# New SBUF addresses for the operands of TensorE in a gated graph network (fp32, three steps)

## The chip, the cores and the metric

The kernel runs on one core of a Trainium2 chip. The metric is the device time of one execution in microseconds (us), the median over several runs.

## The reference

16 graphs have 512 nodes each with 256 features, in x. One adjacency matrix of 512 x 512 serves all of them. Three times, the state h is updated by gates; then x is added and the sum is normalised over the features:

```python
h = x
for _ in range(3):
    a = adj @ h                               # a_in and a_out, the same matrix twice
    av = concatenate([a, a], axis=-1)
    z = sigmoid(av @ w3.T + b3 + h @ u3.T + bu3)
    r = sigmoid(av @ w4.T + b4 + h @ u3.T + bu3)
    hv = tanh(av @ w5.T + b5 + (r * h) @ u5.T + bu5)
    h = (1 - z) * h + z * hv
out = layernorm(x + h)
```

As both halves of `av` are the same, the kernel adds the two halves of w3, w4 and w5 once, at the start.

## The kernel before

**Work.** Each product is made of three matmuls in fp32r, so that it has nearly the precision of fp32: a number is split into a high part (a cast to fp32r) and a low part (the number minus its high part), and `product` (lines 406 to 410) computes w_hi x m_hi, w_hi x m_lo and w_lo x m_hi into one bank of PSUM:

```python
nc.tensor.matmul(bank[:, :], w_hi, m_hi, start=first, stop=False)   # L408
nc.tensor.matmul(bank[:, :], w_hi, m_lo, start=False, stop=False)   # L409
return nc.tensor.matmul(bank[:, :], w_lo, m_hi, start=False, stop=last)   # L410
```

The first operand is stationary (128 x 128, loaded into the array by an LDWEIGHTS of its own), the second is moving (128 partitions x 512 columns, 2048 bytes of each partition). While a matmul streams its moving operand, the stationary operand of the next one is loaded. The profile names a matmul as bank<-moving,stationary.

**Order.** The 16 graphs are worked on in eight pairs. A pair has two slots and three steps, so six units k, alternating between the slots; the slot is k % 2. There are 48 units in all, and TensorE's order in a unit is written out by hand (`pair` in the TensorE block):

- u3: 12 matmuls, moving hT_hi and hT_lo of the slot, stationary tiles of u3T (both shared by r and z);
- w4, w3, w5: 12 each, moving aT_hi and aT_lo, stationary tiles of w4T, w3T, w5T;
- u5: 12, moving rh_hi and rh_lo (r times h), stationary tiles of u5T;
- the adjacency product of the next unit: 24, moving rows of adjT_hi and adjT_lo, stationary tiles of nat_hi and nat_lo of that unit's slot (the state with nodes on the partitions).

That is 84 matmuls a unit and 4032 in all. A stationary tile is 512 bytes of each partition, and the tiles of a matrix lie 512 or 1024 bytes apart.

**The other engines.** ScalarE casts the high parts (aT_hi at L542, hT_hi at L526, rh_hi at L594, nat_hi at L598) and computes the gates; VectorE makes the low parts (aT_lo at L656, hT_lo at L651, rh_lo at L850, nat_lo at L859), adds, multiplies and transposes in blocks. The SP queue moves the transposed state from h_blocks to nat, loads x and stores the output. At the start TensorE transposes adj and the weights (L444), from which the high and low parts are made. Each engine waits on semaphores, for instance w4 on a_lo_ready, u5 on rh_lo_ready and the adjacency product on nat_lo_ready. The last unit has a tail of its own on GpSimd and VectorE.

**SBUF.** `sb(name, shape, dt)` takes the next free bytes of every partition in the order of the calls; 16512 bytes below are taken. A start is rounded up to a multiple of 32 bytes. The calls stand at the head of the kernel, in lines 109 to 151.

Of the kernel before, what the change touches and what calls it, by code (L numbers as in the profile page):

```python
# [52 lines left out]
def gated_graph_steps_kernel(nc: bass.Bass, x, adj, w3_w, w3_b, u3_w, u3_b, w4_w, w4_b,  # L53
                             w5_w, w5_b, u5_w, u5_b, out):
    F32 = mybir.dt.float32
    F32R = mybir.dt.float32r
# [3 lines left out]
    P = 128  # L60
    B, N, D = x.shape
    STEPS = 3
    SLOTS = 2
    PAIRS = B // SLOTS
    UNITS = STEPS * SLOTS
    NT = N // P
    DT = D // P
    HALVES = 2
# [32 lines left out]
    with ctx:  # L101
        def sb(name, shape, dt=F32):
            return ctx.enter_context(nc.sbuf_tensor(name, shape, dt))

        def sem(name):
            return ctx.enter_context(nc.semaphore(name))


        adjT_hi = sb("adjT_hi", [P, NT, N], F32R)
        adjT_lo = sb("adjT_lo", [P, NT, N], F32R)  # L110
        WEIGHTS = ("u3", "w4", "w3", "w5", "u5")
        wT_hi = {w: sb(f"{w}T_hi", [P, DT, D], F32R) for w in WEIGHTS}
        wT_lo = {w: sb(f"{w}T_lo", [P, DT, D], F32R) for w in WEIGHTS}
        BIASES = ("w3", "w4", "w5", "u3", "u5")
        bias_in = sb("bias_in", [P, len(BIASES), DT])
        bias = sb("bias", [P, 3, DT])
        ident = sb("ident", [P, P])
        minus_half = sb("minus_half", [P, NT])
        table_scratch = sb("table_scratch", [P, 1])


        x_in = [sb(f"x_in{s}", [P, NT, D]) for s in range(SLOTS)]
        x_mixed = [sb(f"x_mixed{s}", [P, NT, D]) for s in range(SLOTS)]
        x_res = [sb(f"x_res{s}", [P, NT, D]) for s in range(SLOTS)]
        x_blocks = [sb(f"x_blocks{s}", [P, NT * D]) for s in range(SLOTS)]
        h_blocks = [sb(f"h_blocks{s}", [P, NT * D]) for s in range(SLOTS)]
        nat = [sb(f"nat{s}", [P, NT * D]) for s in range(SLOTS)]
        nat_hi = [sb(f"nat_hi{s}", [P, NT * D], F32R) for s in range(SLOTS)]
        nat_lo = [sb(f"nat_lo{s}", [P, NT * D], F32R) for s in range(SLOTS)]
        hT = [sb(f"hT{s}", [P, DT, N]) for s in range(SLOTS)]  # L130
        hT_hi = [sb(f"hT_hi{s}", [P, DT, N], F32R) for s in range(SLOTS)]
        hT_lo = [sb(f"hT_lo{s}", [P, DT, N], F32R) for s in range(SLOTS)]
        y = [sb(f"y{s}", [P, NT, D]) for s in range(SLOTS)]
        stats = [sb(f"stats{s}", [P, NT, 6]) for s in range(SLOTS)]
        moments = [sb(f"moments{s}", [P, NT, 2]) for s in range(SLOTS)]
        var_eps = [sb(f"var_eps{s}", [P, NT]) for s in range(SLOTS)]
        rstd = [sb(f"rstd{s}", [P, NT]) for s in range(SLOTS)]
        minus_mean = sb("minus_mean", [P, NT])
        last_stats = sb("last_stats", [P, NT, HALVES, 6])


        aT_hi = sb("aT_hi", [P, DT, N], F32R)
        aT_lo = sb("aT_lo", [P, DT, N], F32R)
        u_sb = sb("u_sb", [P, DT, N])
        r_sb = sb("r_sb", [P, DT, N])
        z_sb = sb("z_sb", [P, DT, N])
        v_sb = sb("v_sb", [P, DT, N])
        rh = sb("rh", [P, DT, N])
        rh_hi = sb("rh_hi", [P, DT, N], F32R)
        rh_lo = sb("rh_lo", [P, DT, N], F32R)  # L150
        change = sb("change", [P, DT, N])


        old_product = x_mixed[1][:, :, :].rearrange("p (d t) i -> p d (t i)", d=DT)
# [26 lines left out]
        adj_loaded = [sem(f"adj_loaded{j}") for j in range(HALVES)]  # L181
        w_loaded = {w: sem(f"{w}_loaded") for w in WEIGHTS}
        bias_loaded = sem("bias_loaded")
# [445 lines left out]
        def _(dve):  # L629
# [7 lines left out]
            def transpose_x(p, s):  # L637


                dve.wait_ge(x_mixed_loaded[s], 16 * p + 16)  # L640
                for d in range(DT):
                    nc.vector.transpose(
                        x_blocks[s][:, :].rearrange("p (a d r t) -> p d a t r", a=QUADS, d=DT, t=NT)[:, d],
                        x_mixed[s][:, :, :].rearrange("p t (d i a) -> p d a t i", d=DT, a=QUADS)[:, d],
                    ).then_inc(x_blocks_ready, 1)
# [43 lines left out]

            dve.wait_ge(bias_loaded, 16 * len(BIASES))  # L690
            for i, (a, b) in enumerate((("w3", "u3"), ("w4", "u3"), ("w5", "u5"))):
                nc.vector.tensor_tensor(bias[:, i, :], bias_in[:, BIASES.index(a), :],
                                        bias_in[:, BIASES.index(b), :], ALU.add).then_inc(bias_ready, 1)
            transpose_x(0, 1)
# [214 lines left out]
```

## Time and profile before

| | |
|---|---|
| three timed runs | 955.45 us median (955.29 to 958.05) |
| span of the profiled execution | 953.1 us |
| the timed median over that span | 2.3 us more |
| TensorE matmuls | 4098, busy 937.3 us |
| VectorE | busy 817.3 us |
| ScalarE | busy 472.2 us |
| mean granted TensorE clock | 0.993 |

The span runs from the first to the last instruction of one profiled execution. Busy shares of TensorE say that a matmul was under way; matmuls overlap, so the duration of one (some 0.39 us) is longer than the distance between the starts of two (some 0.23 us). PE stands for TensorE's matmuls, DVE for VectorE, ACT for ScalarE, POOL for GpSimd.

### The profile page before, as it was taken

The numbers are of one execution on the slowest core, as the hardware profiler recorded it, in microseconds if no ns is written. First come the engines' busy times: TensorE is split into PE (matmuls) and PEld (weight loads), VectorE is DVE, ScalarE is ACT, GpSimd is POOL, SyncE is SP. The second block draws the span as 40 slices with busy tenths as digits, with TensorE's granted clock in tenths as the row PEclk, the third lists the DMA queues.
The fourth block names the chain that finished last, engine by engine and source line by source line (L and its number), as shares of the span: only waits on it lengthen the run. The fifth ranks groups of instructions, "written<-read, shape, count | busy, mean of one in ns | idle before, by whom it ended". The sixth has DMA issues, their size and how long they took to land.

```text
span 953.1 us, 11675 instructions
## 1 busy us (share of the span) xinstructions
PE 937.3 (98%) x4098; PEld 766.0 (80%) x4098; DVE 817.3 (86%) x1366; ACT 472.2 (50%) x794; POOL 31.0 (3%) x37
## 2 busy tenths in 40 slices
PE   8999999999999999999999999999999999999994
PEld 7888888888888888888888888888888888888883
DVE  6878799888998889978898888988889888898877
ACT  5544555455544554455445554555445544554443
POOL 1000000000000000000000000000000000000005
PEclk9999999999999999999999999999999999999997
DMA  6321232223222321233113411242113321231111
GB/s 201 87 66 45 58 75 88 67 69 80 48 88 66 103 51 44 88 88 88 44 44 99 120 46 44 46 130 89 44 44 82 116 66 44 64 92 44 45 33 56
DMA packets 67360, 68.90 MB, mean 72 GB/s; under 512 B 5264, under 2 KB 62608, under 8 KB 67344
## 3 DMA queue, kind: packets, MB, share of 16 engines
q1 hardware_dynamic: 67184, 68.70, 26.4%
q8 instruction: 8, 0.13, 0.1%
q14 instruction: 8, 0.07, 0.0%
q0 software_dynamic: 160, 0.01, 0.0%
HBM read 19.40 MB, written 8.39 MB: 29 GB/s over the span
## 4 chain that ended last, share of the span: by engine, by line
PE 97%; POOL 1%; DMA 1%; issue 1%; DVE 1%; ACT 0%; POOLq 0%; SPq 0%; DVEq 0%
PE bank L409 32%; PE bank L408 32%; PE bank L410 32%; DMA adj_in<-in_adj_dram 1%; PE bank L444 0%; POOL hT L399 0%; POOL x_mixed L396 0%; DVE rh_lo L850 0%; POOL rstd L384 0%; DVE y L822 0%; POOLq L101 0%; DVE bank L842 0%; ACT z_sb L602 0%; ACT r_sb L590 0%; DVE rh L846 0%
## 5 line engine op out<-in xcount | busy, mean ns | idle before, releaser
L542 ACT CAST aT_hi<-bank 128x512 fp32r<-128x512 f32 x96 | 56.5, 588 | 206.3 <-PE bank L410 206.3
L409 PE MATMUL bank<-adjT_lo,nat_hi 128*128 128x512 f32 x384 | 153.2, 399 | 0.0
L408 PE MATMUL bank<-adjT_hi,nat_hi 128*128 128x512 f32 x384 | 151.4, 394 | 0.0
L410 PE MATMUL bank<-adjT_hi,nat_lo 128*128 128x512 f32 x384 | 150.5, 392 | 0.0
L842 DVE TENSOR_TENSOR bank<-bank,u_sb 128x512 f32<-128x512 f32 x96 | 67.2, 700 | 87.7 <-PE bank L410 85.3
L570 ACT ACTIVATE v_sb<-bank,bias 128x512 f32<-128x512 f32 x96 | 66.3, 690 | 80.5 <-PE bank L410 80.5
L723 DVE STREAM_TRANSPOSE h_blocks<-hT 128x512 f32<-128x512 f32 x94 | 102.9, 1095 | 0.0
L577 ACT COPY u_sb<-bank 128x512 f32<-128x512 f32 x96 | 56.4, 588 | 76.2 <-PE bank L410 76.2
L590 ACT ACTIVATE r_sb<-bank,bias 128x512 f32<-128x512 f32 x96 | 66.2, 690 | 55.5 <-DVE bank L842 55.4
L408 PEld LDWEIGHTS bank<-adjT_hi,nat_hi 128*128 128x128 f32 x384 | 72.1, 188 | 18.3
L410 PEld LDWEIGHTS bank<-adjT_hi,nat_lo 128*128 128x128 f32 x384 | 72.1, 188 | 17.2
L409 PEld LDWEIGHTS bank<-adjT_lo,nat_hi 128*128 128x128 f32 x384 | 72.1, 188 | 16.8
L602 ACT ACTIVATE z_sb<-bank,bias 128x512 f32<-128x512 f32 x96 | 61.8, 691 | 33.3 <-DVE bank L854 33.3
L408 PE MATMUL bank<-hT_hi,u3T_hi 128*128 128x512 f32 x192 | 76.6, 399 | 0.0
L410 PE MATMUL bank<-hT_hi,u3T_lo 128*128 128x512 f32 x192 | 76.0, 396 | 0.0
L409 PE MATMUL bank<-hT_lo,u3T_hi 128*128 128x512 f32 x192 | 75.8, 395 | 0.0
L410 PE MATMUL bank<-rh_hi,u5T_lo 128*128 128x512 f32 x192 | 75.1, 391 | 0.0
L408 PE MATMUL bank<-aT_hi,w4T_hi 128*128 128x512 f32 x192 | 74.7, 389 | 0.0
L410 PE MATMUL bank<-aT_hi,w4T_lo 128*128 128x512 f32 x192 | 74.7, 389 | 0.0
L408 PE MATMUL bank<-aT_hi,w3T_hi 128*128 128x512 f32 x192 | 74.7, 389 | 0.0
L409 PE MATMUL bank<-aT_lo,w3T_hi 128*128 128x512 f32 x192 | 74.7, 389 | 0.0
L410 PE MATMUL bank<-aT_hi,w3T_lo 128*128 128x512 f32 x192 | 74.7, 389 | 0.0
(99 smaller groups left out, 1919.1 us busy)
## 6 DMA issues: line engine op xcount, KB each, us to landing
nat<-h_blocks SPq DMA_DIRECT2D x188, 128.0 KB, 2.7
x_in<-in_x_dram SPq DMA_DIRECT2D x16, 512.0 KB, 4.2
x_res<-x_in SPq DMA_DIRECT2D x16, 512.0 KB, 3.8
x_mixed<-in_x_dram SPq DMA_DIRECT2D x15, 512.0 KB, 4.1
hT<-x_blocks SPq DMA_DIRECT2D x60, 128.0 KB, 2.8
out_dram<-y SPq DMA_DIRECT2D x15, 512.0 KB, 4.9
adj_in<-in_adj_dram SPq DMA_DIRECT2D x2, 512.0 KB, 5.0
change<-in_L_gnn_u_w_dram SPq DMA_DIRECT2D x2, 256.0 KB, 7.9
```

The costliest lines, as they stand in the source:

```text
L408: nc.tensor.matmul(bank[:, :], w_hi, m_hi, start=first, stop=False)
L409: nc.tensor.matmul(bank[:, :], w_hi, m_lo, start=False, stop=False)
L410: return nc.tensor.matmul(bank[:, :], w_lo, m_hi, start=False, stop=last)
L542: nc.scalar.copy(aT_hi[:, j, :], ra_bank[j][:, :]).then_inc(a_hi_ready, 1)
L570: nc.scalar.activation(v_sb[:, j, :], v_bank[j][:, :], ACT.Tanh, bias=bias[:, 2, j:j + 1]).then_inc(v_ready, 1)
L577: nc.scalar.copy(u_sb[:, j, :], u_bank[j][:, :]).then_inc(u_copied, 1)
L590: nc.scalar.activation(r_sb[:, j, :], ra_bank[j][:, :], ACT.Sigmoid, bias=bias[:, 1, j:j + 1]).then_inc(r_ready, 1)
L602: nc.scalar.activation(z_sb[:, j, :], z_bank[j][:, :], ACT.Sigmoid, bias=bias[:, 0, j:j + 1]).then_inc(z_ready, 1)
L723: nc.vector.transpose(h_blocks[s][:, :].rearrange("p (b t d i) -> p d b t i", b=QUADS, t=NT, d=DT)[:, j], hT[s][:, j, :].rearrange("p (t j ...
L842: nc.vector.tensor_tensor(ra_bank[j][:, :], ra_bank[j][:, :], u_sb[:, j, :], ALU.add).then_inc(r_summed, 1)
```

## The change

The buffers in SBUF are declared in another order, with a filler ahead of them, and nine small ones share two tiles. No instruction, wait or DMA is added, removed or reordered; the shapes stay as they are.

```diff
+        ROW = 2048
+        RESERVED = 16512
+        sb("to_row", [P, (-RESERVED % ROW) // 4])
         adjT_hi = sb("adjT_hi", [P, NT, N], F32R)
         adjT_lo = sb("adjT_lo", [P, NT, N], F32R)
-        wT_hi = {w: sb(f"{w}T_hi", [P, DT, D], F32R) for w in WEIGHTS}
-        wT_lo = {w: sb(f"{w}T_lo", [P, DT, D], F32R) for w in WEIGHTS}
-        bias_in = sb("bias_in", [P, len(BIASES), DT])
-        bias = sb("bias", [P, 3, DT])
-        ident = sb("ident", [P, P])
-        minus_half = sb("minus_half", [P, NT])
-        table_scratch = sb("table_scratch", [P, 1])
-        x_in = [sb(f"x_in{s}", [P, NT, D]) for s in range(SLOTS)]
...
-        nat_hi = [sb(f"nat_hi{s}", [P, NT * D], F32R) for s in range(SLOTS)]
-        nat_lo = [sb(f"nat_lo{s}", [P, NT * D], F32R) for s in range(SLOTS)]
-        hT = [sb(f"hT{s}", [P, DT, N]) for s in range(SLOTS)]
-        hT_hi = [sb(f"hT_hi{s}", [P, DT, N], F32R) for s in range(SLOTS)]
-        hT_lo = [sb(f"hT_lo{s}", [P, DT, N], F32R) for s in range(SLOTS)]
...
+        for w in ("u3", "w4", "u5"):
+            wT_hi[w] = sb(f"{w}T_hi", [P, DT, D], F32R)
+            wT_lo[w] = sb(f"{w}T_lo", [P, DT, D], F32R)
+        nat_hi = [sb("nat_hi0", [P, NT * D], F32R)]
+        nat_lo = [sb("nat_lo0", [P, NT * D], F32R)]
+        hT_hi = [sb("hT_hi0", [P, DT, N], F32R)]
+        hT_lo = [sb("hT_lo0", [P, DT, N], F32R)]
         aT_hi = sb("aT_hi", [P, DT, N], F32R)
         aT_lo = sb("aT_lo", [P, DT, N], F32R)
+        ident = sb("ident", [P, P])
+        nat_hi.append(sb("nat_hi1", [P, NT * D], F32R))
+        nat_lo.append(sb("nat_lo1", [P, NT * D], F32R))
+        rh_hi = sb("rh_hi", [P, DT, N], F32R)
+        rh_lo = sb("rh_lo", [P, DT, N], F32R)
+        small = sb("small", [P, 32])
...
+        wT_hi["w5"] = sb("w5T_hi", [P, DT, D], F32R)
+        wT_lo["w5"] = sb("w5T_lo", [P, DT, D], F32R)
+        moment_space = sb("moment_space", [P, 32])
...
+        wT_hi["w3"] = sb("w3T_hi", [P, DT, D], F32R)
+        wT_lo["w3"] = sb("w3T_lo", [P, DT, D], F32R)
+        stats = [sb(f"stats{s}", [P, NT, 6]) for s in range(SLOTS)]
+        hT_hi.append(sb("hT_hi1", [P, DT, N], F32R))
+        hT_lo.append(sb("hT_lo1", [P, DT, N], F32R))
+        x_in = pair_of("x_in", [P, NT, D], F32)
...
```

Added up in the order of the calls, the buffers that TensorE reads in the loop start at these rests, the high and the low part alike:

| buffer | before: by 64 | by 512 | by 2048 | after: by 64 | by 512 | by 2048 |
|---|---|---|---|---|---|---|
| adjT | 0 | 128 | 128 | 0 | 0 | 0 |
| u3T, w4T, u5T | 0 | 128 | 128 | 0 | 0 | 0 |
| w5T | 0 | 128 | 128 | 0 | 128 | 640 |
| w3T | 0 | 128 | 128 | 0 | 256 | 768 |
| nat, slot 0 | 32 | 288 | 800 | 0 | 0 | 0 |
| nat, slot 1 | 32 | 288 | 800 | 0 | 0 | 512 |
| hT, slot 0 | 32 | 288 | 800 | 0 | 0 | 0 |
| hT, slot 1 | 32 | 288 | 800 | 0 | 448 | 960 |
| aT | 0 | 384 | 1408 | 0 | 0 | 0 |
| rh | 0 | 384 | 1408 | 0 | 0 | 512 |

(nat and hT stand here for nat_hi, nat_lo, hT_hi and hT_lo.) At the start, TensorE also reads adj_in, which goes from rest 0 to rest 32 by 64.

## Rows read from the trace of the kernel before

**Rows 1.** The page, part 1: busy us (share of span) x instructions.

```profile
PE 937.3 (98%) x4098; PEld 766.0 (80%) x4098; DVE 817.3 (86%) x1366; ACT 472.2 (50%) x794; POOL 31.0 (3%) x37
```

**Rows 2.** The page, part 4: the chain that ended last, by engine.

```profile
PE 97%; POOL 1%; DMA 1%; issue 1%; DVE 1%; ACT 0%; POOLq 0%; SPq 0%; DVEq 0%
```

**Rows 3.** Waits of TensorE's matmuls: for whom, us in total, times, longest.

```profile
PE bank L510 <- DVE hT L763: 5.4, 2, 3.9
PE bank L450 <- POOL ident L363: 2.0, 1, 2.0
PE bank L444 <- DMA adj_in<-in_adj_dram: 0.9, 1, 0.9
```

**Rows 4.** Matmuls by operands: count, then busy us, mean ns of one, idle before.

```profile
L409 PE MATMUL bank<-adjT_lo,nat_hi 128*128 128x512 f32 x384 | 153.2, 399 | 0.0
L408 PE MATMUL bank<-adjT_hi,nat_hi 128*128 128x512 f32 x384 | 151.4, 394 | 0.0
L410 PE MATMUL bank<-adjT_hi,nat_lo 128*128 128x512 f32 x384 | 150.5, 392 | 0.0
L408 PE MATMUL bank<-hT_hi,u3T_hi 128*128 128x512 f32 x192 | 76.6, 399 | 0.0
L410 PE MATMUL bank<-hT_hi,u3T_lo 128*128 128x512 f32 x192 | 76.0, 396 | 0.0
L409 PE MATMUL bank<-hT_lo,u3T_hi 128*128 128x512 f32 x192 | 75.8, 395 | 0.0
L410 PE MATMUL bank<-rh_hi,u5T_lo 128*128 128x512 f32 x192 | 75.1, 391 | 0.0
L408 PE MATMUL bank<-aT_hi,w4T_hi 128*128 128x512 f32 x192 | 74.7, 389 | 0.0
```

**Rows 5.** Timeline of TensorE in one unit: start us, duration us, first matmul of each stretch.

```profile
300.87 0.39 PE L408 MATMUL bank<-adjT_hi,nat_hi 128*128 128x512 f32 x1
...
306.24 0.39 PE L410 MATMUL bank<-adjT_hi,nat_lo 128*128 128x512 f32 x1
306.47 0.40 PE L408 MATMUL bank<-hT_hi,u3T_hi 128*128 128x512 f32 x1
...
309.28 0.39 PE L408 MATMUL bank<-aT_hi,w4T_hi 128*128 128x512 f32 x1
...
317.44 0.39 PE L408 MATMUL bank<-rh_hi,u5T_hi 128*128 128x512 f32 x1
```

**Rows 6.** Stretches of that unit: us, busy by engine, clock, DMA share, GB/s.

```profile
300.87:306.47 5.60, 5.60 (x26) 4.51 (x25) 5.46 (x10) 1.28 (x2) 0.00 (x0) 1.00 0.00 0
306.47:309.28 2.81, 2.81 (x14) 2.25 (x12) 2.60 (x6) 1.18 (x2) 0.00 (x0) 1.00 0.00 0
309.28:312.00 2.72, 2.72 (x14) 2.25 (x12) 0.70 (x1) 2.05 (x4) 0.00 (x0) 1.00 0.49 102
```

**Rows 7.** Matmuls by operands, 306.23 to 306.25 us: the unit's last adjacency matmul.

```profile
L410 PE MATMUL bank<-adjT_hi,nat_lo 128*128 128x512 f32 x1 | 0.4, 390 | 0.0
```

**Rows 8.** VectorE's and ScalarE's groups that make low and high parts.

```profile
L850 DVE TENSOR_TENSOR rh_lo<-rh,rh_hi 128x512 fp32r<-128x512 f32 x96 | 67.2, 700 | 3.8
L651 DVE TENSOR_TENSOR hT_lo<-hT,hT_hi 128x512 fp32r<-128x512 f32 x94 | 60.5, 684 | 1.1
...
L594 ACT CAST rh_hi<-rh 128x512 fp32r<-128x512 f32 x96 | 59.7, 622 | 10.9 <-DVE rh L846 10.2
L526 ACT CAST hT_hi<-hT 128x512 fp32r<-128x512 f32 x94 | 53.5, 620 | 0.0
```

**Rows 9.** Timeline of VectorE in that unit: start us, duration us.

```profile
307.36 0.68 DVE L656 TENSOR_TENSOR aT_lo<-bank,aT_hi 128x512 fp32r<-128x512 f32 x1
```

**Rows 10.** The chain that ended last, 925 to 953 us: start us, duration us, what.

```profile
929.80 0.71 DVE bank L842
...
949.74 0.65 DVE y L822 x2
```

More of the change, by code:

```diff
@@ L106, in sem, with pair_of @@
             return ctx.enter_context(nc.semaphore(name))
+        WEIGHTS = ("u3", "w4", "w3", "w5", "u5")
+        BIASES = ("w3", "w4", "w5", "u3", "u5")
+        ROW = 2048
+        RESERVED = 16512
+        def pair_of(name, shape, dt):
+            return [sb(f"{name}{s}", shape, dt) for s in range(SLOTS)]
+        sb("to_row", [P, (-RESERVED % ROW) // 4])
         adjT_hi = sb("adjT_hi", [P, NT, N], F32R)
         adjT_lo = sb("adjT_lo", [P, NT, N], F32R)
-        WEIGHTS = ("u3", "w4", "w3", "w5", "u5")
@@ L112, in gated_graph_steps_kernel @@
-        wT_hi = {w: sb(f"{w}T_hi", [P, DT, D], F32R) for w in WEIGHTS}
-        wT_lo = {w: sb(f"{w}T_lo", [P, DT, D], F32R) for w in WEIGHTS}
-        BIASES = ("w3", "w4", "w5", "u3", "u5")
-        bias_in = sb("bias_in", [P, len(BIASES), DT])
-        bias = sb("bias", [P, 3, DT])
-        ident = sb("ident", [P, P])
-        minus_half = sb("minus_half", [P, NT])
-        table_scratch = sb("table_scratch", [P, 1])
-        x_in = [sb(f"x_in{s}", [P, NT, D]) for s in range(SLOTS)]
-        x_mixed = [sb(f"x_mixed{s}", [P, NT, D]) for s in range(SLOTS)]
@@ L124, in gated_graph_steps_kernel @@
[L124 to L127, printed above, removed]
-        nat_hi = [sb(f"nat_hi{s}", [P, NT * D], F32R) for s in range(SLOTS)]
-        nat_lo = [sb(f"nat_lo{s}", [P, NT * D], F32R) for s in range(SLOTS)]
-        hT = [sb(f"hT{s}", [P, DT, N]) for s in range(SLOTS)]
@@ L131, in gated_graph_steps_kernel @@
-        hT_hi = [sb(f"hT_hi{s}", [P, DT, N], F32R) for s in range(SLOTS)]
-        hT_lo = [sb(f"hT_lo{s}", [P, DT, N], F32R) for s in range(SLOTS)]
[L133 to L138, printed above, removed]
@@ L139, in gated_graph_steps_kernel @@
-        last_stats = sb("last_stats", [P, NT, HALVES, 6])
+        wT_hi, wT_lo = {}, {}
+        for w in ("u3", "w4", "u5"):
[5 more added lines that the diff above has]
+        hT_lo = [sb("hT_lo0", [P, DT, N], F32R)]
         aT_hi = sb("aT_hi", [P, DT, N], F32R)
         aT_lo = sb("aT_lo", [P, DT, N], F32R)
+        ident = sb("ident", [P, P])
@@ new lines, in gated_graph_steps_kernel @@
+        nat_hi.append(sb("nat_hi1", [P, NT * D], F32R))
[3 more added lines that the diff above has]
+        small = sb("small", [P, 32])
+        bias_in = small[:, 0:10].rearrange("p (b t) -> p b t", t=DT)
+        bias = small[:, 10:16].rearrange("p (g t) -> p g t", t=DT)
+        minus_half = small[:, 16:20]
+        minus_mean = small[:, 20:24]
+        wT_hi["w5"] = sb("w5T_hi", [P, DT, D], F32R)
@@ new lines, in gated_graph_steps_kernel @@
+        wT_lo["w5"] = sb("w5T_lo", [P, DT, D], F32R)
+        moment_space = sb("moment_space", [P, 32])
+        moments = [moment_space[:, 8 * s:8 * s + 8].rearrange("p (t m) -> p t m", m=2) for s in range(SLOTS)]
+        var_eps = [moment_space[:, 16 + 4 * s:20 + 4 * s] for s in range(SLOTS)]
+        rstd = [moment_space[:, 24 + 4 * s:28 + 4 * s] for s in range(SLOTS)]
+        wT_hi["w3"] = sb("w3T_hi", [P, DT, D], F32R)
+        wT_lo["w3"] = sb("w3T_lo", [P, DT, D], F32R)
+        stats = [sb(f"stats{s}", [P, NT, 6]) for s in range(SLOTS)]
@@ new lines, in gated_graph_steps_kernel @@
+        hT_hi.append(sb("hT_hi1", [P, DT, N], F32R))
+        hT_lo.append(sb("hT_lo1", [P, DT, N], F32R))
+        x_in = pair_of("x_in", [P, NT, D], F32)
+        x_mixed = pair_of("x_mixed", [P, NT, D], F32)
+        x_res = pair_of("x_res", [P, NT, D], F32)
+        x_blocks = pair_of("x_blocks", [P, NT * D], F32)
+        h_blocks = pair_of("h_blocks", [P, NT * D], F32)
+        nat = pair_of("nat", [P, NT * D], F32)
+        hT = pair_of("hT", [P, DT, N], F32)
+        y = pair_of("y", [P, NT, D], F32)
@@ L148, in gated_graph_steps_kernel @@
         rh = sb("rh", [P, DT, N])
-        rh_hi = sb("rh_hi", [P, DT, N], F32R)
-        rh_lo = sb("rh_lo", [P, DT, N], F32R)
         change = sb("change", [P, DT, N])
+        last_stats = sb("last_stats", [P, NT, HALVES, 6])
+        table_scratch = sb("table_scratch", [P, 1])
         old_product = x_mixed[1][:, :, :].rearrange("p (d t) i -> p d (t i)", d=DT)
```

## The prediction

> **What bounds the kernel now.** I read the page's engine table first: TensorE is busy 98% of the span, VectorE 86% [rows 1]. Busy matmuls prove little, because they overlap, so I read the chain that ended last: 97% of it is TensorE, spread evenly over the three matmul lines of `product` [rows 2]. The table of waits agrees: TensorE waited 8.3 us in all, and never for an operand inside the loop over units [rows 3]. So from about 9 us to 929.8 us the time is the number of matmuls times the distance from one start to the next.
>
> That distance is the thing to read. The 4032 fp32r matmuls all have one shape (128x128 stationary, 512 columns moving), yet the table by operands gives them different durations: 389 ns in the w4 products, 392 to 399 ns in the adjacency and u3 products [rows 4]. The timeline shows the distances in one unit: 24 adjacency matmuls from 300.87 to 306.47, 5.60 us, so 233.3 ns each; 12 of u3 to 309.28, 2.81 us, 234.2 ns each; then 36 of w4, w3 and w5 to 317.44, 8.16 us, 226.7 ns each [rows 5]. The windows over these stretches exclude two easy explanations: the granted clock is 1.00 (2.4 GHz) in all three, and the two slow stretches have no DMA traffic while the w4 stretch after them moves 102 GB/s [rows 6].
>
> What differs is where the operands lie. By the table of starts above, aT, rh and all weights begin at a multiple of 64 bytes; nat_hi, nat_lo, hT_hi and hT_lo begin 32 bytes off one. The adjacency products have an off stationary operand (nat) and a good moving one; u3 has an off moving operand (hT) and good weights; w4, w3, w5 and u5 have none off. A fourth case confirms it: the last u5 matmul of a unit has good operands, but while it streams, the next weights, nat_hi, are loaded. It alone raises the mean of its group from 389 to 391 ns (one in four, so about 8 ns on each) [rows 4]. I read the distance as set by the pair of what streams and what is loaded meanwhile, and as lengthened whenever one of the two starts 32 bytes off. That is correlation over four cases; the trace has no case with both off.
>
> **The change, part by part.** Instructions, order, waits, DMAs and queues stay as they are; only addresses move. There is no added wait and no step moved past a queue.
>
> *nat at multiples of 64.* Per unit 24 matmuls go from 233.3 to 226.7 ns: 24 x 6.67 = 160 ns. Over 48 units, 7.7 us.
>
> *hT_hi, hT_lo at multiples of 64.* Per unit 12 matmuls go from 234.2 to 226.7 ns: 12 x 7.5 = 90 ns. Over 48 units, 4.3 us.
>
> *The load of nat_hi under the last u5 matmul.* 192 x 2 ns = 0.4 us [rows 4].
>
> Sum: 12.4 us. The groups' mean durations, used instead, give 384 x (5 + 10 + 3) + 192 x (10 + 7 + 6) + 192 x 2 ns = 11.7 us [rows 4], a check that does not use the timeline.
>
> *New distances between the two streams.* Before, every fast pair has the moving operand at rest 384 by 512 and the weights at 128, a distance of 256. After, w3 keeps 256, w5 has 384, u3 of slot 1 has 448, and all others have 0: both adjacency slots, u3 of slot 0, w4 and u5. By 2048 nothing single can be said, since the stationary tiles of one matrix already step by 512 through all four rests, and before, all of them ran at 226.7. Equal rests occur once in the trace: the last adjacency matmul streams adjT_hi (rest 128) while u3T_hi (128) is loaded. It took 390 ns [rows 7], and the distance to the next, 306.24 to 306.47, is 0.23 us [rows 5]. So equal rests cost at most some 3 ns over 226.7, and its neighbours were still off, which may explain that. I take zero. The bounds: down to one column a cycle at the granted 2.4 GHz, 512 / 2.4 = 213.3 ns, a gain of 13.3 ns each; up to the worst row, 399 against 389, a loss of 10 ns each.
>
> The Trainium skill, page "SBUF — State Buffer", section "Specifications (TRN2)", gives SBUF lines of 16 bytes and a penalty for crossing to a new one. By that rule a start 32 bytes off is as good as any and the sum would be zero; the 233.3 against 226.7 ns above disagrees.
>
> *The other engines' addresses.* Their tiles move too, at no cost that I can see: VectorE's subtraction takes 684 ns where hT lies 32 bytes off and 700 ns where rh lies on 64; ScalarE's cast takes 620 and 622 ns [rows 8]. adj_in goes from a multiple of 64 to 32 off; it feeds 16 transposes in the first 9 us, and at 10 ns each that is 0.2 us, the bound; I take zero.
>
> *Whether the saving reaches the end.* A unit shrinks from 19.3 to about 19.04 us. VectorE, the next busiest, is busy 86% of the span [rows 1], some 16.6 us of a unit, so it doesn't take over. The tightest operand is aT_lo: its subtraction ends near 308.04 and w4 starts at 309.28 [rows 5, 9], 1.24 us of cover, of which the shorter u3 stage takes 0.09. If that cover went, TensorE would stand before w4. The tail runs on other engines from 929.80 to the end at 953 [rows 10]; it starts earlier by what is saved and keeps its length.
>
> So the span goes from 953.1 to 940.7 us. The median of the timed runs, 955.45, lies 2.3 us over the profiled span; I take that as unchanged: **943.0 us**.
>
> **The rivals.**
>
> *1. Distances matter, for the better.* The pairs that change distance, 72 of 84 a unit, may drop below 226.7 ns. For it: 226.7 is still 13.3 ns over one column a cycle, and the trace has only one distance among fast pairs, so 226.7 may be its price rather than a floor. Against: the one equal-rest load shows no drop. A quarter of the 13.3 ns on 72 x 48 = 3456 matmuls is 11.5 us, so 931.5; all of it would be 46 us, 897. As an estimate from the Trainium skill, page "TensorE: Matmul & The Clock Gate", section "Back-to-back issue gap", N / 2.4 + 2.5 ns or 215.8 ns would give 899 if all 4032 reached it; no row here shows a 512-column matmul so fast. Chance 0.14.
>
> *2. Equal rests cost a little.* 54 matmuls a unit have them (24 adjacency, 6 of u3 on average, 12 w4, 12 u5), 2592 in all. At 1 to 3 ns each, what the one row allows, 2.6 to 7.8 us of the gain go: 945.6 to 950.8. Chance 0.14.
>
> *3. Slower: equal rests collide in earnest.* Two streams at the same rest by 512 meet in the same place of SBUF at every start, and each such matmul pays the worst price in the trace, 10 ns: 2592 x 10 = 25.9 us against 12.4 saved, so 968.9. It decides from 12.4 us / 2592 = 4.8 ns each. For it: so many pairs are put at distance 0 that a small price counts. Against: 390 ns in [rows 7]. Chance 0.09.
>
> *4. Only the streaming side counts.* The adjacency keeps 233.3 ns and only u3 gains: 955.45 - 4.3 = 951.1. Against: the adjacency streams an operand that is good already. Chance 0.04. This is what a rule would do here of the Trainium skill, page "TensorE: Matmul & The Clock Gate", section "Step-by-step: what each phase is for": loading the next weights takes no read bandwidth from the running matmul. The 8 ns on the matmul that streams rh while nat_hi is loaded speaks against it.
>
> *5. The change does nothing.* The slow stretches are slow for another reason, say which engine wrote their operands and when. 955.4. Against: aT and rh are written by the same two engines in the same way, and the code of all products is one function. Chance 0.07; this is also the time by the 16-byte rule above.
>
> **How the numbers follow.** The forecast, every pair at 226.7 ns, has 0.52, with its own range of 941 to 945. About 0.3% (2.9 us) is what a measurement can tell from no change. Faster by more: the forecast and rivals 1, 2 and 4, 0.84. Within: rival 5, 0.07. Slower: rival 3, 0.09. The range 928 to 953 leaves out rivals 3 and 5 and the deeper third of rival 1, 0.20 together.
>
> **What would show it.** Right: in the table by operands, adjacency and u3 groups at 389 ns like w4, a unit of 19.04 us in the timeline, VectorE's share of the span a little up, the tail as long as before. Rival 1 shows as groups below 389 ns in all but w3; rival 2 as 390 to 392 ns in w4 and u5, which were at 389; rival 3 as 395 ns or more there, with w3 left at 389; rival 4 as adjacency groups unchanged; rival 5 as no group moved. Should the groups fall to 389 and the time not follow, TensorE must show new idle time before w4 or u5, and my reading of the cover is wrong.

## The result, and the profile after

The changed kernel took 950.52 us (median of four runs, 949.99 to 950.59) against 955.38 for the kernel before: a ratio of 0.9946, 95% interval 0.9935 to 0.9958. It gained 4.9 us where 12.4 were forecast. The span went from 953.1 to 948.8 us.

The page of the changed kernel, its span and part 1 (busy us, share of the span, instructions):

```profile
span 948.8 us, 11675 instructions
...
PE 932.7 (98%) x4098; PEld 765.8 (81%) x4098; DVE 814.4 (86%) x1366; ACT 471.6 (50%) x794; POOL 31.0 (3%) x37
```

The same number of instructions as in [rows 1], and TensorE is as full as before, so the question is again what one matmul takes. The matmuls by operands, after (count, busy us, mean ns of one, idle before; the three lines of `product` are now L428 to L430):

```profile
L428 PE MATMUL bank<-adjT_hi,nat_hi 128*128 128x512 f32 x384 | 149.5, 389 | 0.0
...
L428 PE MATMUL bank<-aT_hi,w5T_hi 128*128 128x512 f32 x192 | 76.1, 396 | 0.0
...
L428 PE MATMUL bank<-rh_hi,u5T_hi 128*128 128x512 f32 x192 | 75.7, 394 | 0.0
...
L428 PE MATMUL bank<-hT_hi,u3T_hi 128*128 128x512 f32 x192 | 75.3, 392 | 0.0
...
L428 PE MATMUL bank<-aT_hi,w3T_hi 128*128 128x512 f32 x192 | 74.7, 389 | 0.0
```

The reader is to hold these against [rows 4]. The adjacency came down from 394 to 389 ns, as forecast. u3 came only part of its way, from 399 to 392. And two groups that were good before, w5 and u5, are now the slow ones. The timeline of two units, first the one of slot 1, then that of slot 0, says in which slot u3 is still slow (start us, duration us, first matmul of each stretch):

```profile
299.76 0.39 PE L428 MATMUL bank<-adjT_hi,nat_hi 128*128 128x512 f32 x1
...
305.20 0.39 PE L428 MATMUL bank<-hT_hi,u3T_hi 128*128 128x512 f32 x1
...
308.00 0.39 PE L428 MATMUL bank<-aT_hi,w4T_hi 128*128 128x512 f32 x1
...
310.74 0.39 PE L428 MATMUL bank<-aT_hi,w3T_hi 128*128 128x512 f32 x1
...
313.47 0.40 PE L428 MATMUL bank<-aT_hi,w5T_hi 128*128 128x512 f32 x1
...
316.26 0.40 PE L428 MATMUL bank<-rh_hi,u5T_hi 128*128 128x512 f32 x1
...
319.02 0.39 PE L428 MATMUL bank<-adjT_hi,nat_hi 128*128 128x512 f32 x1
...
324.46 0.39 PE L428 MATMUL bank<-hT_hi,u3T_hi 128*128 128x512 f32 x1
...
327.18 0.39 PE L428 MATMUL bank<-aT_hi,w4T_hi 128*128 128x512 f32 x1
...
329.90 0.39 PE L428 MATMUL bank<-aT_hi,w3T_hi 128*128 128x512 f32 x1
...
332.62 0.40 PE L428 MATMUL bank<-aT_hi,w5T_hi 128*128 128x512 f32 x1
...
335.42 0.40 PE L428 MATMUL bank<-rh_hi,u5T_hi 128*128 128x512 f32 x1
...
338.17 0.39 PE L428 MATMUL bank<-adjT_hi,nat_hi 128*128 128x512 f32 x1
```

Twelve matmuls at 226.7 ns, called the good time here, take 2.72 us; twenty-four take 5.44. Read that way:

| stretch | distance by 256 | slot 1, us | slot 0, us | over the good time, both |
|---|---|---|---|---|
| adjacency | 0 | 5.44 | 5.44 | 0 |
| u3 | 64 in slot 1, 0 in slot 0 | 2.80 | 2.72 | 0.08 |
| w4 | 0 | 2.74 | 2.72 | 0.02 |
| w3 | 0 | 2.73 | 2.72 | 0.01 |
| w5 | 128 | 2.79 | 2.80 | 0.15 |
| u5 | 0 | 2.76 | 2.75 | 0.07 |

(Distance: the start of the stationary operand that is loaded less the start of the moving one, by 256 bytes, from the table of starts. The prediction took it from the other side and by 512: its 384 for w5 and 448 for u3 of slot 1 are 128 and 64 here.) Two units lose 0.33 us, 24 such pairs 7.9 us, and 12.4 - 7.9 = 4.5 us agrees with the 4.3 by which the span fell. So the gain was not lost on other engines or in a wait: TensorE gave it back itself, in longer distances from start to start at other places. The tail is as long as before: the chain leaves TensorE here and runs to 948.8, 23.3 us later, as in [rows 10].

```profile
925.45 0.71 DVE bank L862
```

### The profile page after: what moved, and what is told of

It reads as the page before. It is cut to its first block, busy times and chain, and to the rows that moved or that the text cites. A ratio compares the mean times of both kernels' runs of the same rounds, so it can differ in the third digit from the quotient of the medians.

```text
span 948.8 us, 11675 instructions
## 1 busy us (share of the span) xinstructions
PE 932.7 (98%) x4098; PEld 765.8 (81%) x4098; DVE 814.4 (86%) x1366; ACT 471.6 (50%) x794; POOL 31.0 (3%) x37
## 4 chain that ended last, share of the span: by engine, by line
PE 97%; POOL 1%; DMA 1%; issue 1%; DVE 1%; ACT 0%; POOLq 0%; SPq 0%; DVEq 0%
PE bank L428 32%; PE bank L430 32%; PE bank L429 32%; DMA adj_in<-in_adj_dram 1%; PE bank L464 0%; POOL hT L419 0%; POOL x_mixed L416 0%; DVE rh_lo L870 0%; POOL moment_space L404 0%; DVE y L842 0%; POOLq L101 0%; DVE bank L862 0%; ACT r_sb L610 0%; ACT z_sb L622 0%; DVE rh L866 0%
## 5 line engine op out<-in xcount | busy, mean ns | idle before, releaser
L428 PE MATMUL bank<-adjT_hi,nat_hi 128*128 128x512 f32 x384 | 149.5, 389 | 0.0
L430 PE MATMUL bank<-adjT_hi,nat_lo 128*128 128x512 f32 x384 | 149.4, 389 | 0.0
L429 PE MATMUL bank<-adjT_lo,nat_hi 128*128 128x512 f32 x384 | 149.4, 389 | 0.0
L590 ACT ACTIVATE v_sb<-bank,small 128x512 f32<-128x512 f32 x96 | 66.3, 690 | 85.4 <-PE bank L430 85.4
L610 ACT ACTIVATE r_sb<-bank,small 128x512 f32<-128x512 f32 x96 | 65.7, 689 | 56.6 <-DVE bank L862 56.6
L428 PEld LDWEIGHTS bank<-adjT_hi,nat_hi 128*128 128x128 f32 x384 | 72.1, 188 | 15.0
L430 PEld LDWEIGHTS bank<-adjT_hi,nat_lo 128*128 128x128 f32 x384 | 72.1, 188 | 15.0
L622 ACT ACTIVATE z_sb<-bank,small 128x512 f32<-128x512 f32 x96 | 61.9, 689 | 33.3 <-DVE bank L874 33.3
L726 DVE TENSOR_TENSOR change<-v_sb,hT 128x512 f32<-128x512 f32 x94 | 64.4, 685 | 13.9 <-ACT v_sb L590 13.9
L428 PE MATMUL bank<-aT_hi,w5T_hi 128*128 128x512 f32 x192 | 76.1, 396 | 0.0
L429 PE MATMUL bank<-aT_lo,w5T_hi 128*128 128x512 f32 x192 | 75.9, 395 | 0.0
L428 PE MATMUL bank<-rh_hi,u5T_hi 128*128 128x512 f32 x192 | 75.7, 394 | 0.0
L430 PE MATMUL bank<-aT_hi,w5T_lo 128*128 128x512 f32 x192 | 75.7, 394 | 0.0
L428 PE MATMUL bank<-hT_hi,u3T_hi 128*128 128x512 f32 x192 | 75.3, 392 | 0.0
L430 PE MATMUL bank<-hT_hi,u3T_lo 128*128 128x512 f32 x192 | 75.2, 392 | 0.0
L430 PE MATMUL bank<-rh_hi,u5T_lo 128*128 128x512 f32 x192 | 75.2, 391 | 0.0
```

Of the source, the lines that this page charges most:

```text
L590: nc.scalar.activation(v_sb[:, j, :], v_bank[j][:, :], ACT.Tanh, bias=bias[:, 2, j:j + 1]).then_inc(v_ready, 1)
L610: nc.scalar.activation(r_sb[:, j, :], ra_bank[j][:, :], ACT.Sigmoid, bias=bias[:, 1, j:j + 1]).then_inc(r_ready, 1)
L622: nc.scalar.activation(z_sb[:, j, :], z_bank[j][:, :], ACT.Sigmoid, bias=bias[:, 0, j:j + 1]).then_inc(z_ready, 1)
L726: nc.vector.tensor_tensor(change[:, j, :], v_sb[:, j, :], hT[s][:, j, :], ALU.subtract).then_inc(diff_ready, 1)
```

## The experiments

**Theory A**, made from the table above: it is not the start by 64 bytes that counts but the distance by 256 bytes between the operand that streams and the one that is loaded meanwhile. All bad pairs, before (160 for the adjacency, 96 for u3) and after (64 for u3 of slot 1, 128 for w5), have a distance other than 0; all good ones have 0. u5, w4 and w3 have distance 0 and lose a little only next to a bad stretch. **Theory B**: something about slot 1 or about the place of w5T. The rival that the prediction held: a start off a multiple of 64 costs by itself.

**Both bad ones moved.** The declarations of hT_hi1, hT_lo1 and w5T go up behind aT_lo, so that they start at rest 0 by 512:

```diff
         aT_lo = sb("aT_lo", [P, DT, N], F32R)
+        hT_hi.append(sb("hT_hi1", [P, DT, N], F32R))
+        hT_lo.append(sb("hT_lo1", [P, DT, N], F32R))
+        wT_hi["w5"] = sb("w5T_hi", [P, DT, D], F32R)
+        wT_lo["w5"] = sb("w5T_lo", [P, DT, D], F32R)
...
```

> hT_hi1, hT_lo1 and w5T go to rest 0 by 512, so that every pair of moving operand and stationary operand lies a multiple of 256 bytes apart (w3 stays at 256). Theory A, the distance between the two by 256 decides: every group of fp32r matmuls at a mean of 389 ns, 226.7 ns from start to start, span 941 us, median 942.7. Theory B, something else about slot 1 or about the place of w5T in SBUF: u3 of slot 1 stays at 233.3 ns and w5 near 233, median near 950.5. Theory C, rests by 512 must be equal: w3, at 256, has 389 only by luck of its neighbours and rises once they change; median 944 to 947.

Measured: 942.58 us, ratio to the kernel before 0.9872 (0.9856 to 0.9889), span 940.7. Its matmuls by operands:

```profile
L428 PE MATMUL bank<-adjT_hi,nat_hi 128*128 128x512 f32 x384 | 149.5, 389 | 0.0
L428 PE MATMUL bank<-hT_hi,u3T_hi 128*128 128x512 f32 x192 | 74.8, 390 | 0.0
...
L428 PE MATMUL bank<-aT_hi,w3T_hi 128*128 128x512 f32 x192 | 74.7, 389 | 0.0
L428 PE MATMUL bank<-aT_hi,w5T_hi 128*128 128x512 f32 x192 | 74.7, 389 | 0.0
```

All groups are at 389 or 390 ns, w3 at distance 256 too. Theory C falls, and so does B for slot 1; that the place of w5T as such is not the cause either is shown by the maps below. This is the time the prediction gave to the changed kernel, and the layout beats both kernels.

**The same, 32 bytes off.** The filler ahead is 32 bytes longer; nothing else differs.

```diff
-        sb("to_row", [P, (-RESERVED % ROW) // 4])
+        sb("to_row", [P, (-RESERVED % ROW) // 4 + 8])
```

> The same as the kernel with both moved, but the filler is 32 bytes longer, so that all operands of TensorE in the loop start 32 bytes off a multiple of 64 and all distances stay as they are. Theory A, only the distance counts: same time as without the 32 bytes, 942.7, all groups at 389 ns. Rival, what the prediction took: a start off a multiple of 64 costs by itself; then all 4032 matmuls pay the 6.7 to 7.5 ns that adjacency and u3 paid before, 27 to 30 us, median 970.

Measured: 942.49 us, ratio 0.9866 (0.9850 to 0.9883), span 940.7. Not one operand of the loop starts at a multiple of 64, and the groups don't notice:

```profile
L429 PE MATMUL bank<-adjT_lo,nat_hi 128*128 128x512 f32 x384 | 149.4, 389 | 0.0
L429 PE MATMUL bank<-hT_lo,u3T_hi 128*128 128x512 f32 x192 | 74.7, 389 | 0.0
```

That settles the rival: multiples of 64 are worth nothing in themselves. The Trainium skill, page "SBUF — State Buffer", section "Specifications (TRN2)", has SBUF lines of 16 bytes. By it a start 32 bytes off stands at the head of a line, as a start at 0 does, and this pair of runs agrees (942.49 against 942.58 us), with both operands 32 bytes off.

**One of the two alone.** hT of slot 1 alone moved, and w5T alone moved, each the two lines of the diff above.

> The changed kernel with hT_hi1 and hT_lo1 alone moved from rest 448 to rest 0 by 512. Theory A: u3 of slot 1 falls from 233.3 to 226.7 ns, the first w4 matmuls after it too, 24 units x (12 x 6.7 + 20 ns) = 2.4 us; median 948.1. Theory B: no change, 950.5.

> The changed kernel with w5T alone moved from rest 128 to rest 0 by 512. Theory A: w5 falls from about 233 to 226.7 ns, the last w3 and the first u5 matmuls too, 48 units x (76 + 6 + 31 ns) = 5.4 us; median 945.1. Theory B: no change, 950.5.

Measured: 948.72 us (ratio 0.9929, 0.9913 to 0.9946) and 945.89 us (0.9911, 0.9894 to 0.9928). In the profile of the first, u3 is good and w5 is still bad; in that of the second, w5 and u5 are good and u3 is not. The matmuls by operands, first with hT of slot 1 moved:

```profile
L428 PE MATMUL bank<-aT_hi,w5T_hi 128*128 128x512 f32 x192 | 76.1, 396 | 0.0
...
L428 PE MATMUL bank<-rh_hi,u5T_hi 128*128 128x512 f32 x192 | 75.7, 394 | 0.0
...
L428 PE MATMUL bank<-hT_hi,u3T_hi 128*128 128x512 f32 x192 | 74.8, 390 | 0.0
```

then w5T moved:

```profile
L428 PE MATMUL bank<-hT_hi,u3T_hi 128*128 128x512 f32 x192 | 75.3, 392 | 0.0
...
L428 PE MATMUL bank<-aT_hi,w5T_hi 128*128 128x512 f32 x192 | 74.7, 389 | 0.0
...
L428 PE MATMUL bank<-rh_hi,u5T_hi 128*128 128x512 f32 x192 | 74.7, 389 | 0.0
```

Between 394 and 389 ns u5T did not move, and rh went up by 4096 bytes, which leaves its rests as they were; with hT of slot 1 moved, rh went up by 8192 bytes and u5 stayed at 394. What changed is the stretch ahead of u5. So a bad stretch slows the first good matmuls behind it. In the timeline of the changed kernel the first seven of u5, from 316.26 us to the start of the eighth,

```profile
317.88 0.39 PE L429 MATMUL bank<-rh_lo,u5T_hi 128*128 128x512 f32 x1
```

take 1.62 us where seven at the good time take 1.59; the other five take 1.14 us, which is the good time.

The medians fell by 1.8 and 4.6 us for 2.4 and 5.4 expected, but the four runs of each spread over 1.4 and 3.7 us. The traces tell it more sharply. From the first matmul of u3 to the start of the last one of u5 there are 916.38 us in the changed kernel (16.91 to 933.29), 913.98 with hT of slot 1 moved (18.18 to 932.16), 910.94 with w5T moved (16.48 to 927.42) and 908.54 with both (17.02 to 925.56): 2.4, 5.4 and 7.8 us less, as expected. The spans fell by 1.2, 5.8 and 8.1 us, because the executions don't begin alike. With hT of slot 1 moved the adjacency products began late:

```profile
10.33 0.48 PE L428 MATMUL bank<-adjT_hi,nat_hi 128*128 128x512 f32 x1
```

The changed kernel began them at 9.11 us, the one with w5T moved at 8.66.

**The kernel before with two fillers.** No reordering at all:

```diff
+        sb("fill_a", [P, 24])
         x_in = [sb(f"x_in{s}", [P, NT, D]) for s in range(SLOTS)]
...
+        sb("fill_b", [P, 40])
         aT_hi = sb("aT_hi", [P, DT, N], F32R)
```

> The kernel before with two fillers and nothing else: 96 bytes ahead of x_in, so that nat and hT start at rest 384 by 512, and 160 bytes ahead of aT, so that aT and rh start at rest 128; adjT and the weights stay at 128. All distances by 256 are then 0. Theory A, distance by 256: all groups at 389 ns, 942.7 us, as good as the rearranged layout. Rival, rests near 0 by 512 or 2048 are worth something in themselves: slower than 942.7 by over 1 us.

Measured: 942.79 us, ratio 0.9881 (0.9864 to 0.9897), span 940.5. The adjacency and u3, the slow groups of [rows 4], are at the good time (L410 here is L408 before):

```profile
L410 PE MATMUL bank<-adjT_hi,nat_hi 128*128 128x512 f32 x384 | 149.5, 389 | 0.0
...
L410 PE MATMUL bank<-hT_hi,u3T_hi 128*128 128x512 f32 x192 | 74.8, 390 | 0.0
```

Two lines give as much as the best layout here (942.49 us); rests near 0 are worth nothing more.

**A map of distances.** Four kernels put all operands at rest 0 by 512 and shift some of them, with this helper in place of the declarations; starts that are not multiples of 32 come from a longer tile of which the first words are left out (slip).

```diff
+        def at(rest, name, size, slip=0):
+            lead = (rest - used[0]) % 512
+            if lead:
+                sb(f"lead_{name}", [P, lead // 4])
+            used[0] += lead + 4 * size + 4 * slip
+            used[0] += -used[0] % 32
+            return sb(name, [P, size + slip], F32R)[:, slip:slip + size]
+        REST = {"u3": (0, 0), "w4": (32, 0), "w3": (0, 0), "w5": (64, 0), "u5": (0, 0)}
+        NAT = ((128, 0), (192, 0))
```

> All operands at rest 0 by 512 but w4T at 32, w5T at 64, nat of slot 0 at 128 and nat of slot 1 at 192, so that one run shows four distances by 256, each with clean stages between. Theory A in its plain form: every distance but 0 costs the same, 6.7 ns a matmul (233.3 ns from start to start), whatever its size; time 942.7 + 48 x (12 + 12 + 24) x 6.7 ns = 958 us, some more for the first matmuls after each. Rival: the price grows with the distance, or only odd multiples of 32 cost more than 7 ns, so that w4 at 32 differs clearly from w5 at 64 and from nat at 128.

> The same with w4T at 8 bytes, w5T at 16, nat of slot 0 at 240 and nat of slot 1 at 224. Theory A in its plain form: 233.3 ns in all four, 958 us. Rival, a granule of 16 or 32 bytes, within which a start makes no difference: w4 at 8 and w5 at 16 stay at 226.7 ns, only nat pays, 950 us.

> The map again: w4T at 48 by 256, w5T at 112, nat of slot 0 at 208 and nat of slot 1 at 144, all else at 0. The first two maps gave 226.7 ns at 16 and 240, and 229 to 233 at 32, 64, 128, 192 and 224. Theory A with a free zone of 16 bytes to either side of 0: all four pay, 229 to 234 ns, about 957 us. Rival: more free places in between; then one of the four stays at 226.7. A distance that is better than 0 would show as a mean below 226.7 ns.

> aT starts 8 bytes off, w4T also (distance 0), w3T at 0 (distance -8), w5T at 16 (distance 8); nat of slot 0 at 176 and of slot 1 at 80. In the second map, w4T 8 bytes off alone cost 4.4 ns. Theory A, distance alone: w4 226.7 ns, w3 and w5 about 231. Rival, an operand that is not on a multiple of 16 bytes pays by itself: w4 at about 231 or more, although its distance is 0. Nat at 176 and 80 pays 2 to 8 ns in both.

Measured: 957.0, 949.09, 956.45 and 959.82 us, a single run each. The readings come from the timeline, as above: the first matmul of a stretch and of the next, over 12 or 24. In the first map, nat of slot 1 (192) and nat of slot 0 (128):

```profile
302.11 0.39 PE L429 MATMUL bank<-adjT_hi,nat_hi 128*128 128x512 f32 x1
...
307.60 0.39 PE L429 MATMUL bank<-hT_hi,u3T_hi 128*128 128x512 f32 x1
...
321.40 0.40 PE L429 MATMUL bank<-adjT_hi,nat_hi 128*128 128x512 f32 x1
...
326.99 0.39 PE L429 MATMUL bank<-hT_hi,u3T_hi 128*128 128x512 f32 x1
```

In the second, w4 (8 bytes), w5 (16) and nat of slot 0 (240):

```profile
307.68 0.40 PE L429 MATMUL bank<-aT_hi,w4T_hi 128*128 128x512 f32 x1
...
310.45 0.39 PE L429 MATMUL bank<-aT_hi,w3T_hi 128*128 128x512 f32 x1
...
313.17 0.39 PE L429 MATMUL bank<-aT_hi,w5T_hi 128*128 128x512 f32 x1
...
315.89 0.39 PE L429 MATMUL bank<-rh_hi,u5T_hi 128*128 128x512 f32 x1
...
318.61 0.39 PE L429 MATMUL bank<-adjT_hi,nat_hi 128*128 128x512 f32 x1
...
324.05 0.39 PE L429 MATMUL bank<-hT_hi,u3T_hi 128*128 128x512 f32 x1
```

In the third, nat of slot 1 (144):

```profile
302.10 0.39 PE L429 MATMUL bank<-adjT_hi,nat_hi 128*128 128x512 f32 x1
...
307.54 0.39 PE L429 MATMUL bank<-hT_hi,u3T_hi 128*128 128x512 f32 x1
```

In the fourth, where aT starts 8 bytes off, w4 (8 off as well, distance 0), then w3 (distance -8) and w5 (distance 8):

```profile
311.25 0.39 PE L430 MATMUL bank<-aT_hi,w4T_hi 128*128 128x512 f32 x1
...
314.03 0.40 PE L430 MATMUL bank<-aT_hi,w3T_hi 128*128 128x512 f32 x1
...
316.85 0.39 PE L430 MATMUL bank<-aT_hi,w5T_hi 128*128 128x512 f32 x1
...
319.64 0.40 PE L430 MATMUL bank<-rh_hi,u5T_hi 128*128 128x512 f32 x1
```

The whole map, with the stretches not shown read the same way, in ns from start to start. The timeline gives times to 0.01 us, so a mean over 12 matmuls is good to some 0.8 ns and one over 24 to some 0.4, and closer rows are not told apart. A mean also holds what the stretch ahead left behind: in the first map u3 of slot 0, at distance 0 behind nat at 128, takes 2.74 us (326.99 to 329.73) instead of 2.72.

| distance by 256 | ns |
|---|---|
| 0 | 226.7 |
| 16, 144, 240 | 226.7 |
| 8 | 230.8 |
| 192 | 228.8 |
| 176 | 230.0 |
| 208, 80 | 231.7, 232.1 |
| 32, 48, 64 (weights), 112 | 232.5 |
| 128 (nat), 224 | 232.9 |
| 64 (hT of slot 1, after) | 233.3 |
| 160, 96 (both before) | 233.3, 234.2 |
| 0, both operands 8 bytes off | 231.7 |
| -8 and 8, moving operand 8 bytes off | 235.0, 232.5 |

So theory A in its plain form is refuted in detail. Distance 0 is good, a distance of 16 either way also, but 144 is good as well, against what was expected of it, and for starts on multiples of 16 the price of the others runs from 2 to 7.5 ns. And distance alone is not enough: with both operands 8 bytes off a multiple of 16, w4 pays 5.0 ns at distance 0. No distance was below 226.7. Nor is it the place of w5T as such (theory B): in the first map it starts 48 bytes further on than in the second, and w5 goes from 226.7 to 232.5 ns. Two of the four times lie near a figure expected, but by luck: 949.09 near the 950 of the granule of 16 or 32 bytes, though w4 at 8 bytes pays and nat at 240 does not, and 956.45 near the 957 for four places that pay, though only three do and stretches behind them make up for it (u5 behind w5, 2.76 us instead of 2.72).

**Fewer columns to load.** In the kernel with both moved, stationary tiles of w3 have 64 columns and of w4 32:

```diff
+                width = {"w3": 64, "w4": 32}.get(w, P)
                 for d in range(DT):
-                    cols = slice(j * P, (j + 1) * P)
-                    done = product(bank, wT_hi[w][:, d, cols], ...
+                    cols = slice(j * P, j * P + width)
+                    done = product(bank[0:width, :], wT_hi[w][:, d, cols], ...
```

> The kernel with both moved, with stationary tiles of w3 cut to 64 columns and of w4 to 32: half and three quarters of the output features of z and r are left out of these products, so the output is another. It asks what the 13.3 ns over 512 / 2.4 = 213.3 ns are that even the good pairs pay. If the load of the next stationary tile takes time from the streaming operand, the distance falls with the columns loaded: 220 ns in w3, 216.7 in w4, span shorter by 48 x 12 x (6.7 + 10) = 9.6 us, 931. If the 13.3 ns are a fixed price of each matmul, 226.7 ns in both and 940.7.

Measured: 948.8 us in a single run, span 947.0, 6.3 us longer than with full tiles. The loads did become shorter (in the good kernels one takes 188 ns), and yet the 24 matmuls of w4 and w3 became slower, 231.7 and 230.8 ns. First the loads (busy us, mean ns of one, idle before), then the timeline:

```profile
L428 PEld LDWEIGHTS bank<-aT_hi,w3T_hi 128*64 128x64 f32 x192 | 25.7, 134 | 19.5
...
L428 PEld LDWEIGHTS bank<-aT_hi,w4T_hi 128*32 128x32 f32 x192 | 20.9, 109 | 19.9 <-issue 0.3
```

```profile
307.32 0.39 PE L428 MATMUL bank<-aT_hi,w4T_hi 128*32 128x512 f32 x1
...
310.10 0.39 PE L428 MATMUL bank<-aT_hi,w3T_hi 128*64 128x512 f32 x1
...
312.87 0.39 PE L428 MATMUL bank<-aT_hi,w5T_hi 128*128 128x512 f32 x1
```

Both readings expected are wrong: the price neither falls with the columns loaded nor is fixed. The edit narrows the output of these matmuls together with the load, so the run doesn't say which of the two slows them.

## Why the prediction was wrong

**What bounds the kernel**: right. Addresses alone moved the time, the clock and the instructions being the same, and the span followed the distance from start to start.

**nat at multiples of 64**, 7.7 us: right in size (5.60 to 5.44 us a unit, 0.16 x 48 = 7.7), wrong in reason. nat is good because it is at distance 0 from adjT, not because it is at a multiple of 64: with nat and adjT both 32 bytes off a multiple of 64 it is as good, and in the first map, at 128 and 192 by 256, both multiples of 64, it takes 232.9 and 228.8 ns. That the size came out right is luck of this layout.

**hT at multiples of 64**, 4.3 us: 2.4 came. Slot 0 gave its half, 0.09 x 24 = 2.2; slot 1 gave 0.01 x 24 = 0.2, because its new distance is 64.

**New distances, "I take zero"**: this is the step that failed. It cost 7.9 us: u3 of slot 1 0.08 x 24 = 1.9 us (what hT above fell short by), w5 0.15 x 24 = 3.6, u5 behind w5 0.07 x 24 = 1.7, w4 and w3 0.7 together. Both bounds were wide enough, 13.3 ns down and 10 up, and the measured 6 to 7 lies inside. The zero rested on one row, 390 ns where equal rests meet, and that row speaks for distance 0 alone, not for w5 and u3 of slot 1; for these stood only the rule that a slow pair is one with a start off a multiple of 64, which the runs refute. The trace of before held the other reading: all its fast pairs were at one distance, 256 (0 by 256), and both slow kinds at another, 160 and 96. The prediction saw the first half of that, and looked for danger at the equal rests (rivals 2 and 3). They turned out to be the safe ones; the price lay on the unequal ones, w5 and hT of slot 1, for which no rival named a loss.

**The 2.3 us between span and time**: mis-sized a little. In the profiled run of the changed kernel it is 1.8 us (950.59 less 948.8), so the time fell by 4.9 us and the span by 4.3.

**The rivals.** The measured 950.5 lies inside the stated range, at the upper end of rival 2 and near the 951.1 of rival 4. That is chance, as neither was at work. Rival 1, distances for the better: no pair fell below 226.7 ns. Rivals 2 and 3: equal rests cost nothing. Rival 4, only the streaming side counts: refuted by the kernel with two fillers, where adjT stayed and nat moved, and the adjacency went from 394 to 389 ns. The rule beside it, that loading takes no read bandwidth from a running matmul (the Trainium skill, page "TensorE: Matmul & The Clock Gate", section "Step-by-step: what each phase is for"), does not give these times: moving w5T alone, which is only ever loaded, took its matmuls from 396 to 389 ns, so the place of the loaded operand counts. Whether it does so by taking read bandwidth is not shown. Rival 5, the change does nothing: refuted.

**Other engines, cover and tail**: right. TensorE has no new waits in the loop, and in the kernels at 942.6 us the whole saving reached the end.

## What to carry to other kernels

Where matmuls of one shape have different distances from start to start, and clock and waits are the same, compare the start of each moving operand with that of the stationary operand loaded under it: in this fp32r kernel, a distance of a multiple of 256 bytes, both on multiples of 32, was always good (226.7 ns) except just behind a bad stretch, and most others cost 2 to 7.5 ns each; the kernel before lost 1.3% of its time by them. Two fillers of 96 and 160 bytes did as much as the best layout. A rule drawn from correlated cases should be written out for each new pair in all readings that fit (by 64, by 256, by distance) before a term is set to zero.

## What the runs showed of the hardware that was not expected

- The price depends on a pair of operands, not on either one: with all operands moved by 32 bytes the time stayed within 0.1 us (942.58 and 942.49). A start 8 bytes off a multiple of 16 is the exception: it cost 5.0 ns at distance 0 too.
- The time of a matmul depends on the ones before it: u5, at distance 0, had a mean of 394 ns behind a bad w5 and 389 behind a good one.
- Stationary tiles of 64 and 32 columns had shorter loads (134 and 109 ns instead of 188), and yet their matmuls were slower, 230.8 and 231.7 ns instead of 226.7.

What mechanism gives 226.7 ns, why 144 is as good as 0, and why narrower stationary tiles cost time is open: no run here shows it.
